# The last feed-forward norm, its token rows and its router logits made per chunk inside the attention output stage

**Profiler page.** One profiled execution on the slowest core, in us unless ns is written; L12 is line 12 of the kernel. 1 busy time (PEld: TensorE's weight loads), 2 busy tenths in 40 slices (PEclk: granted clock), 3 DMA queues, 4 the chain that ended last, 5 costly groups with the idle time before them and its releaser, 6 DMA issues. The chain is left out here.

```text
span 850.5 us, 8634 instructions
## 1 busy us (share of the span) xinstructions
PE 568.5 (67%) x2142; PEld 341.2 (40%) x2142; DVE 533.3 (63%) x875; ACT 341.3 (40%) x575; POOL 474.2 (56%) x371
## 2 busy tenths in 40 slices
PE   6770577766677864079999359996747651577772
PEld 3320122222222243057677237884234240466661
DVE  3666999999999737024344346998959362233333
ACT  5765543443434262023333264665213620122332
POOL 2154898998979910227676125774347002277771
PEclk9895789999999985579999688997978955699995
DMA  3000656443353166001111404000000010011115
GB/s 114 4 9 8 136 105 113 109 108 93 97 117 106 50 203 198 19 16 54 46 52 47 112 1 149 0 0 1 0 0 0 1 50 19 9 53 54 50 51 158
DMA packets 43974, 53.39 MB, mean 63 GB/s; under 512 B 6304, under 2 KB 28896, under 8 KB 43552
## 3 DMA queue, kind: packets, MB, share of 16 engines
q1 hardware_dynamic: 38944, 42.70, 19.1%
q0 software_dynamic: 4992, 10.23, 4.1%
HBM read 44.39 MB, written 8.52 MB: 62 GB/s over the span
## 5 line engine op out<-in xcount | busy, mean ns | idle before, releaser
L967 PE MATMUL PS<-prod,ident 128*128 128x512 f32 x256 | 135.0, 658 | 37.4 <-POOL prod L1032 33.0
L1032 POOL TENSOR_TENSOR prod<-st,cs 128x1024 f32<-128x1024 f32 x64 | 149.0, 2354 | 17.4 <-DVE st L1071 17.4
L1071 DVE TENSOR_TENSOR_SCAN st<-PS,st,db 128x512 f32<-128x512 f32 x128 | 155.5, 1265 | 0.0
L1003 ACT ACTIVATE PS<-delta,a_neg 128x512 f32<-128x512 f32 x128 | 88.1, 691 | 113.9 <-DVE st L1071 113.8
L433 POOL DMA_INDIRECT y_rows_f<-ob_f,dest_f x78 | 76.9, 986 | 81.3 <-DVE ob_f L547 62.7
L425 POOL DMA_INDIRECT xb_f<-h_rows_f,src_f x78 | 75.5, 968 | 61.9 <-DVE src_f L520 38.8
L336 PE MATMUL PS<-expert_w,xt_f 128*128 x312 | 102.4, 452 | 0.0
L394 ACT ACTIVATE sg_f<-PS 128x352 f32<-128x352 f32 (+1 forms) x78 | 33.1, 424 | 153.2 <-PE PS L336 153.2
L967 PEld LDWEIGHTS PS<-prod,ident 128*128 128x128 f32 x256 | 50.3, 206 | 98.4 <-POOL prod L1032 51.1
L542 DVE TENSOR_TENSOR hid_f<-sg_f,PS 128x352 f32<-128x352 f32 (+1 forms) x78 | 36.8, 472 | 71.3 <-PE PS L336 51.7
L329 PE MATMUL PS<-ident,xb_f 128*128 128x128 f32 x78 | 25.4, 325 | 77.0 <-issue 51.9
(11 more groups left out here) (254 smaller groups left out, 1054.8 us busy)
## 6 DMA issues: line engine op xcount, KB each, us to landing
cs<-bc_rows SPq DMA_DIRECT2D x64, 256.0 KB, 3.5
bb<-bc_rows SPq DMA_DIRECT2D x20, 256.0 KB, 4.4
yb_f<-y_rows_f SPq DMA_DIRECT2D x16, 256.0 KB, 4.9
expert_w<-in_w SPq DMA_DIRECT2D x2, 1408.0 KB, 7.8
expert_w<-in_w SPq DMA_DIRECT2D x4, 512.0 KB, 10.1
h_rows_f<-rows_f SPq DMA_DIRECT2D x8, 256.0 KB, 2.5
expert_w<-in_w SPq DMA_DIRECT2D x2, 1024.0 KB, 6.6
xb_f<-h_rows_f,src_f POOLq DMA_INDIRECT x78, 2.5
```

The source lines that it names most:

```text
L967: mm = pe.matmul(bank(Y_BANK + j), ident[:], prod[:, n % RP, j, :], start=(n == 0), stop=(n == NS - 1))
L1003: act.activation(bank(DA_BANK + (n % RA) * HV + j), delta[:, j, c * CH:(c + 1) * CH], ACT.Exp, scale=a_neg[:, j, n:n + 1]).then_inc(da_rea ...
L1032: pool.tensor_tensor(prod[:, n % RP], st[:, n], cs[:, n % RC, :].unsqueeze(1).broadcast_to([P, HV, CH]), ALU.mult).then_inc(prod_ready, 1)
L1071: dve.tensor_tensor_scan(st[:, n, j, :], bank(DA_BANK + (n % RA) * HV + j), db[:, n % RB, j, :], initial=st[:, n, j, CH - 1:CH], op0=ALU.m ...
```

**Timings so far.**

| what | value |
|---|---|
| median of 3 runs | 856.81 us (852.79 to 858.57) |
| the profiled execution: time, span | 852.95 us, 850.5 us |
| busy over the span: PE, DVE, ACT, POOL | 67%, 63%, 40%, 56% |
| granted TensorE clock, 626 to 668 us (the attention output stage) | 0.83 |
| granted TensorE clock, 668 to 677 us and 677 to 684 us (norm, logits) | 1.00 and 0.57 |
| granted TensorE clock, 684 to 709 us (routing) | 0.50 |
| VectorE busy, 626 to 668 us | 32.08 of 42.00 us |

**Reference program.**

```python
# layer 1, 16 heads of 64, M = 32 random features per head
qp = softmax_kernel(q, P, is_query=True)
kp = softmax_kernel(k, P, is_query=False)
k_cumsum = kp.sum(axis=-2)
D_inv = 1.0 / jnp.einsum('bhnm,bhm->bhn', qp, k_cumsum)
ctx = jnp.einsum('bhnm,bhne->bhme', kp, v)
out = jnp.einsum('bhme,bhnm,bhn->bhne', ctx, qp, D_inv)
x = x + ga * (out @ Wo + bo)
h = _layernorm(x, axis=-1) * (1 + cb) + sb
logits = h @ router_w.T + router_b          # then softmax, top 2, experts on h
x = x + gb * ffn(h)
```

**Modification.** The separate norm stage ahead of the last `moe` goes. `attend` now runs the norm for a chunk at a time, in the midst of the query tiles of the later chunks: mean and variance on TensorE (one bank each), centring and scaling on VectorE, square, Ln, Exp and the modulation on ScalarE. It also transposes h to token rows, stores them, and makes the logits, which ScalarE copies out of PSUM. The bias is added to all of x once at the start, and x is updated by one VectorE instruction that reads the projection's bank, without ob. The table of ScalarE is loaded by hand at the start of the stage. The loops over chunks are unrolled, the sum for the next tile now also crosses chunk boundaries, and qt holds two chunks in place of four. `moe` gets the stored rows and the logits as `given`, and leaves its own transposes and stores out. The mean and the logits of a chunk share a bank. Tile 0 to 3 of a chunk is `t` in the code. The new class `ChunkNorm` holds the steps of the norm, and `RowsOut` those of the rows and logits. Of `attend` the lines after are shown, and those left out are its `total`, `scaled` and `turn`, which do what they did before for one tile.

```diff
+        class ChunkNorm:
...
+            def mean(self, pe, c):
+                pe.matmul(bank(self.mean_bank(c)), mean_w[:], x[:, c * CH:(c + 1) * CH],
+                          start=True, stop=True).then_inc(self.mean_ready, 1)
...
+            def centre(self, dve, c):
+                dve.wait_ge(self.mean_ready, c + 1)
...
+                dve.tensor_tensor(self.xc[:, c % self.ring, :], x[:, c * CH:(c + 1) * CH], bank(self.mean_bank(c)),
+                                  ALU.subtract).then_inc(self.centred, 1)
...
+            def square(self, act, c):
+                act.wait_ge(self.centred, c + 1)
...
+                act.activation(self.sq[:, c % self.ring, :], self.xc[:, c % self.ring, :],
+                               ACT.Square).then_inc(self.squared, 1)
...
+            def variance(self, pe, c):
+                pe.wait_ge(self.squared, c + 1)
+                pe.matmul(bank(self.var_bank(c)), mean_w[:], self.sq[:, c % self.ring, :],
+                          start=True, stop=True).then_inc(self.var_ready, 1)
+
...
+            def root(self, act, c):
+                s = self.sq[:, c % self.ring, :]
+                act.wait_ge(self.var_ready, c + 1)
+                act.activation(s, bank(self.var_bank(c)), ACT.Ln, bias=ln_eps[:]).then_inc(self.log_ready, 1)
+                act.wait_ge(self.log_ready, c + 1)
+                act.activation(s, s, ACT.Exp, scale=-0.5).then_inc(self.rstd_ready, 1)
...
+            def norm(self, dve, c):
+                k = c % self.ring
+                dve.wait_ge(self.rstd_ready, c + 1)
+                dve.tensor_tensor(self.xc[:, k, :], self.xc[:, k, :], self.sq[:, k, :],
+                                  ALU.mult).then_inc(self.normed, 1)
...
+            def modulate(self, act, c):
+                act.wait_ge(self.normed, c + 1)
+                act.activation(h[:, c * CH:(c + 1) * CH], self.xc[:, c % self.ring, :], ACT.Identity,
+                               bias=self.shift, scale=self.scale).then_inc(self.h_ready, 1)
+
+        class RowsOut:
...
+            def turn(self, pe, c):
+                pe.wait_ge(self.norm.h_ready, c + 1)
+                for t in range(TPC):
+                    mm = pe.transpose(bank(self.rows_bank(c))[:, t * P:(t + 1) * P],
+                                      h[:, c * CH + t * P:c * CH + (t + 1) * P], ident[:])
+                mm.then_inc(self.rows_psum, 1)
+
+            def logits(self, pe, c):
+                pe.wait_ge(self.norm.h_ready, c + 1)
+                for t in range(TPC):
+                    mm = pe.matmul(bank(self.logit_bank(c))[:, t * NE:(t + 1) * NE],
+                                   h[:, c * CH + t * P:c * CH + (t + 1) * P], wg[:, self.layer, :],
+                                   start=True, stop=True, skip_group_check=True)
+                mm.then_inc(self.logit_psum, 1)
...
+            def take_rows(self, act, c):
+                act.wait_ge(self.rows_psum, c + 1)
...
+                act.activation(self.rows[:, c % self.ring].rearrange("p t d -> p (t d)"), bank(self.rows_bank(c)),
+                               ACT.Copy).then_inc(self.rows_ready, 1)
+
+            def take_logits(self, act, c):
+                act.wait_ge(self.logit_psum, c + 1)
+                act.activation(lg[:, c * TPC:(c + 1) * TPC, :].rearrange("p t e -> p (t e)"),
+                               bank(self.logit_bank(c))[:, 0:TPC * NE], ACT.Copy).then_inc(self.logit_ready, 1)
...
+            def store(self, sp, c):
+                sp.wait_ge(self.rows_ready, c + 1)
+                sp.dma_start(self.dram[c * CH:(c + 1) * CH].rearrange("(t p) d -> p t d", p=P),
+                             self.rows[:, c % self.ring]).then_inc(self.rows_stored[c], 16)
...
+                h_rows = given.dram if given else nc.dram_tensor(f"h_rows_{tag}", (T, P), F32, kind="Internal").ap()
...
-                    for c in range(NC):
+                    for c in range(0 if given else NC):
...
-                    for t in range(NT):
+                    for t in range(0 if given else NT):
...
-                    for c in range(NC):
+                    for c in range(0 if given else NC):
...
-                    pool.wait_ge(rows_stored, 16 * NC)
+                    if given:
+                        for done in given.rows_stored:
+                            pool.wait_ge(done, 16)
+                    else:
+                        pool.wait_ge(rows_stored, 16 * NC)
...
-                    psl = PS[:, 0:NT * NE].rearrange("p (t e) -> p t e", e=NE)
+                    if given:
+                        dve.wait_ge(given.logit_ready, NC)
+                    psl = lg[:] if given else PS[:, 0:NT * NE].rearrange("p (t e) -> p t e", e=NE)
...
+                RG, RQ, RT = 2, 4, 2
...
+                O_BANK, MEAN_BANK, VAR_BANK, ROWS_BANK = RQ, RQ + 1, RQ + 2, RQ + 3
+                norm = ChunkNorm("f1", 1, 3, 4, ctx, lambda c: MEAN_BANK, lambda c: VAR_BANK)
+                out_rows = RowsOut("f1", 1, ctx, norm, lambda c: ROWS_BANK, lambda c: MEAN_BANK)
...
+                @block.sync
+                def _(sp):
+                    for c in range(NC):
+                        out_rows.store(sp, c)
+                    for done in out_rows.rows_stored:
+                        sp.wait_ge(done, 16)
...
+                    def add_x(c):
+                        dve.wait_ge(o1_ready, c + 1)
+                        dve.wait_ge(x1_biased, 1)
+                        xc = x[:, c * CH:(c + 1) * CH]
+                        dve.scalar_tensor_tensor(xc, bank(O_BANK), mod[:, 1, 2:3], xc,
+                                                 ALU.mult, ALU.add).then_inc(x1_added, 1)
...
+                    total(0)
+                    for c in range(NC):
                         for t in range(TPC):
+                            scaled(c * TPC + t)
+                            if t == 0 and c > 1:
+                                norm.centre(dve, c - 2)
+                            if t == 2 and c > 0:
+                                add_x(c - 1)
+                            if t == 2 and c > 1:
+                                norm.norm(dve, c - 2)
+                    norm.centre(dve, NC - 2)
                     add_x(NC - 1)
+                    norm.norm(dve, NC - 2)
+                    norm.centre(dve, NC - 1)
+                    norm.norm(dve, NC - 1)
...
+                    def project(c):
+                        pe.wait_ge(qt_ready, (c + 1) * TPC)
+                        if c > 0:
+                            pe.wait_ge(x1_added, c)
+                        for g in range(G):
+                            mm = pe.matmul(bank(O_BANK), cwo[:, g, :], qt[:, c % RT, g, :],
+                                           start=(g == 0), stop=(g == G - 1))
+                        mm.then_inc(o1_ready, 1)
+
+                    def mean(c):
+
+                        pe.wait_ge(x1_added, c + 1)
+                        if c > 0:
+                            pe.wait_ge(out_rows.logit_ready, c)
+                        norm.mean(pe, c)
+
+                    def rows(c):
+                        if c > 0:
+                            pe.wait_ge(out_rows.rows_ready, c)
+                        out_rows.turn(pe, c)
+                        out_rows.logits(pe, c)
+
+                    for c in range(NC):
                         for t in range(TPC):
+                            turn(c * TPC + t)
+                            if t == 0 and c > 0:
+                                project(c - 1)
+                            if t == 1 and c > 1:
+                                norm.variance(pe, c - 2)
+                            if t == 3 and c > 1:
+                                rows(c - 2)
+                            if t == 3 and c > 0:
+                                mean(c - 1)
+                    project(NC - 1)
+                    norm.variance(pe, NC - 2)
+                    rows(NC - 2)
+                    mean(NC - 1)
+                    norm.variance(pe, NC - 1)
+                    rows(NC - 1)
...
+                    act.preload_act_table_set("natural_log_exp_and_others")
+                    act.activation(x[:], x[:], ACT.Identity, bias=ga_bo[:]).then_inc(x1_biased, 1)
+
+                    def turned(t):
+                        c = t // TPC
+                        act.wait_ge(qt_psum, t + 1)
+                        if t % TPC == 0 and c >= RT:
+                            act.wait_ge(o1_ready, c - RT + 1)
+                        act.activation(qt[:, c % RT, :, t % TPC * P:(t % TPC + 1) * P],
+                                       bank(t % RQ).rearrange("p (g t) -> p g t", g=G), ACT.Copy).then_inc(qt_ready, 1)
+
+                    for c in range(NC):
                         for t in range(TPC):
+                            turned(c * TPC + t)
+                            if t == 0 and c > 1:
+                                norm.square(act, c - 2)
+                            if t == 1 and c > 1:
```

(129 more changed lines are left out.)

**After the run.** The kernel now needs 1.2% more time.

The changed kernel takes 865.93 us in the median (865.02 to 866.65, 4 runs), the kernel before 855.35 us (852.79 to 858.57) beside it: a ratio of 1.0121, 95% interval 1.0081 to 1.0161. The span of the profiled execution is 864.8 us, that of before 850.5 us. Every ratio in this document compares undisturbed executions alone, those within 1.5% of the fastest of their kernel, and differs by up to 0.2% from the quotient of the medians beside it.

A forecast was written before the change was run, and what follows sets the result against it. One chain was taken to bound the stretch: query tiles 31.4 us, then 27.6 us to routing. The last tile about 11 us later and a tail of 26.5 us gave net 10 us slower: 867 us, range 857 to 876.

The forecast's parts named there:

- Slower, 867 us, within 857 to 876: Whole kernel: net 10 us slower, 867 us; slower by over 1% had chance 0.58, faster by over 1% 0.07.
- The last query tile comes about 11 us later: Query tiles: chunks 2 and 3 add 10 us, a slow-clock projection 1 to 2, the cross-chunk sum saves 1.
- The sum for the third chunk: Query tiles, from TensorE's first turn of chunk 2 or 3: projection through logits and mean, 13 us in place of 7.9.
- The tail is about 26.5 us, hardly shorter: Last query tile to first routing step: about 26.5 us against 27.6, as two chunks still run one after the other.
- a slower clock: Tail, last query tile to routing: 2 us of the forecast 26.5 us.
- the engines decouple and the time stays even: Rival: tiles grow only 3.5 us (five VectorE steps), tail 24 us at full clock, 857 us; within 1% had chance 0.35.

**Why the prediction was right in its time, and which term was mis-sized.**

**The main cause.** The change makes the kernel slower, by 1.21% (0.81 to 1.61), because the norm between the query tiles puts the stage's chain onto TensorE, whose work there is broken up by waits, so that much of it runs at the 1.2 GHz level. The clock itself was no lower over the tiles than before (0.77 and 0.78); but before, VectorE never waited for TensorE there, and now it waits 12.0 us for TensorE and ScalarE. In the traces the stage from the first query tile to the first routing step grew from 59.0 to 72.7 us. With matmuls that nobody reads put into TensorE's waits, the same order of work had a clock of 0.93 in the tiles and 0.95 in the tail and took 62.5 us: so 10.2 of the 13.7 us are matmuls of the chain at the lower clock (4.2 in the tiles, 6.0 in the tail). By the ratios, 1.0121 without and 1.0027 with them, it is 0.9%, about 8 us. The rest, 3.5 us of the stage, is what the order and the other parts of the change cost together. The kernel before loses to the clock as well: with the same matmuls ahead of its logits its ratio was 0.9959 (0.9921 to 0.9997), where the changed kernel with the clock held was at 1.0027 (0.9995 to 1.0058). So between the two kernels, each with such matmuls, 0.7% or about 6 us of the time remain (roughly 0.2 to 1.2%, by the two intervals); their stages differ by 4.9 us (62.5 and 57.6). The kernel before was not wholly at the full clock even so: 24 of its 32 passes of logits took 4.42 us, where the first 8 took 1.06.

**That it is the place of the norm, not another part of the change.** With the unrolled code, the update of x from the projection's bank, the table loaded by hand and the stores in the stage all kept, and only the norm put behind the last tile, the stage took 62.2 us and the kernel 854.29 us, a ratio of 1.0017 (0.9995 to 1.0039). So the place of the norm is worth 10.5 us of the stage, and the other parts 3.2 us net. How much of that 3.2 us is clock was not run.

**"Slower, 867 us, within 857 to 876": right.** The kernel took 865.93 us. The way, a round trip through the engines in each chunk that puts VectorE behind TensorE, is the forecast one. That the time came within about 1 us is in part luck: the terms gave 10 us, and in the traces the stage lost 13.7; the medians differ by 10.6.

**"The last query tile comes about 11 us later": right to the microsecond, by luck, from two terms of which one was too large and one too small.** The tiles took 42.4 us in place of 31.4. The sum for the third chunk was 13 us at full speed, and TensorE went from that chunk's first tile to the next one's in 13.07 us (648.00 to 661.07). But that held a mean at the lower clock; with the clock held it was 12.0 us. The step in it that could be avoided was the mean behind rows and logits, for the sake of a bank that both use: with the logits in the projection's bank and the mean ahead of the rows, this chunk took 10.6 us. Over all tiles the growth was 6.8 us with the clock held, where the sum had 9, and the clock cost 4.2 us, where it had 1 to 2.

**"The tail is about 26.5 us, hardly shorter": this is the term that was mis-sized.** It took 30.3 us. The forecast had 2 us for a slower clock, and it was 6.0: with the clock held the tail took 24.4 us, which is the sum without that term. The prediction took the clock for a surcharge on a few matmuls. But mean, variance, rows and logits of the last two chunks stand alone between waits for ScalarE and VectorE, and nearly all ran slow: means of 2.05 us and a variance of 2.07 where 1.02 is the length at full clock, logits of 1.71 where 0.96 is. The clock from 682 us to the end of the stage was 0.59.

**The rival, "the engines decouple and the time stays even": it didn't happen.** It allowed 3.5 us for the tiles, and they grew by 11.0. VectorE can't run ahead, since ahead of a chunk's last tile it takes the norm step of the chunk two before, which waits 1.9 us for ScalarE, and ScalarE has waited for TensorE's variance. Its tail of 24 us at the full clock is what the tail took with the clock held, 24.4.

**Order and clock hang together, and that is why either could seem the whole cause.** Another bank for the logits, with the mean moved ahead of the rows, brought the stage from 72.7 to 62.9 us, 9.8 us. At a held clock the same edit is worth 4.7 us (62.5 to 57.9): the other half is clock, which stayed at 1.00 where it had been 0.79. That it stayed because the mean now stands in the wait is likely and not shown: 2.17 us of that wait were left. Both edits together came to 850.45 us, a ratio of 0.9959 (0.9931 to 0.9987) to the kernel before. The Trainium skill, on the page "TensorE: Matmul & The Clock Gate" under "HAM oscillation — how this bites in real kernels", describes a kernel in which each burst of matmuls begins slow again after a wait for a DMA. The trace agrees only in part: the clock falls and comes back here too, but the waits are for other engines, and behind the wait of 3.03 us the burst began at the full clock (0.98 up to 658.9 us) and fell about 2 us later (0.50 from there to 663.0 us).

**What stays open.** The medians put the loss at 10.6 us and the two traces at 13.7, within the interval; the shares above are the traces'. The wait for the stores at the stage's end was not run by itself. In the changed kernel the last logits are copied at 699.5 us and the next stage begins at 701.2, so it is under 2 us. Which of the waits, or of the short matmuls between them, makes the clock fall was not separated.

**What to carry to other kernels.**

Work moved into a stage is free only while the engine that sets the stage's pace doesn't come to wait for it: follow one chunk through all engines in program order, and where an engine's next tile stands behind a step that needs three others, the stage has become a round trip. Price the matmuls that then stand alone between waits at the lower clock, by a row of the same shape at that clock, and look for work to put in their waits first; a bank shared by two steps of different chunks can be what forbids it. An experiment that fills waits with matmuls nobody reads tells the clock's share from the rest, if the trace shows that the waits stayed and the clock rose.

**What the runs showed of the hardware.**

A filled wait can be worth as much as a shortened one: 13 unread matmuls (2.97 us) ahead of a tile and 2 ahead of the mean shortened no wait, and took 10.2 us off the stage together with their like, where the other order with the other bank took 9.8. The clock was lost with no long wait near: with 10 unread matmuls ahead of that tile the waits left in the third chunk were 0.87 and 0.38 us, and the mean behind them still took 2.00 us; with 13 ahead of the tile, where 0.22 us was left, and 2 ahead of the mean, it took 1.10. But the length of a wait alone doesn't decide it: with the logits in another bank and the mean moved, 2.17 us were left ahead of the same tile, and the projection behind it took 3.67 us, at a clock of 1.00.
